# The first 24 expert tiles planned after twelve of sixteen pairs and begun within the last pairs' chain, with smaller padding

### What is the reference?

```python
h = _L0_tok_ref(x, ...)                       # 64 rows per image
h = jnp.concatenate([h, txt], axis=1)         # 192 rows per sequence
h = h + _L0_attn_ref(_layernorm(h), ...)
h = h + _L0_ffn_ref(_layernorm(h), ...)

def _L0_ffn_ref(x, router_w, w1, b1, w2, b2, gamma, beta):
    logits = xf @ router_w
    gate_vals, idx = jax.lax.top_k(logits, 2)
    gates = jax.nn.softmax(gate_vals, axis=-1)
    for e in range(8):
        h = jax.nn.relu(xf @ w1[e] + b1[e]) @ w2[e] + b2[e]
        y = _layernorm(xf + h, gamma[e], beta[e])
        out = out + jnp.sum(jnp.where(idx == e, gates, 0.0), axis=-1)[:, None] * y
```

### Which lines change?

The first 24 tiles are planned on DVE (`plan_early`) right after pair 11's slots. After twelve pairs at least 24 tiles are full, whatever the routing, so these are full tiles in rows that are already sent. The other 32 tiles are planned after pair 15 as before, over what is left, in six pieces that stand between DVE's steps of tiles 5 to 10.

```diff
-PADS = (COLS + G) // P
+EARLY, EARLY_PAIRS = 24, 12
+assert EARLY * G <= 2 * COLS * EARLY_PAIRS - NE * (G - 1)
...
-            def pad(p):
+            def pad(e):
                 sp.wait_ge(padi_made, 1)
-                for e in range(NE):
-                    row = sp.value_load(padi[0:1, e:e + 1], min_val=0, max_val=NE * CAP - PADS * P)
-                    sp.dma_start(sorted_d[bass.ds(row, PADS * P), :].rearrange("(p c) d -> p (c d)", c=PADS),
-                                 padrow[:, :, :].rearrange("p c d -> p (c d)")).then_inc(tails_sent, 16)
+                row = sp.value_load(padi[0:1, e:e + 1], min_val=0, max_val=NE * CAP - P)
+                sp.dma_start(sorted_d[bass.ds(row, P), :], padrow[:, 0, :]).then_inc(tails_sent, 16)
...
             load_weights(0)
             load_weights(1)
-            for p in range(PAIRS - 6, PAIRS):
+            for p in range(EARLY_PAIRS - 6, EARLY_PAIRS):
                 after_dma(sp, sent, p, 6)
-            sp.wait_ge(pads_sent, 16)
-            sp.wait_ge(tails_sent, 16 * NE)
...
             for g in range(6, GRID):
+                if g == EARLY:
+                    sp.wait_ge(plan_made, 2)
+                    for p in range(PAIRS - 6, PAIRS):
+                        after_dma(sp, sent, p, 6)
+                    sp.wait_ge(pads_sent, 16)
+                    sp.wait_ge(tails_sent, 16 * NE)
...
                 load(g)
                 load_weights(g)
+                if 0 <= g - PAD_AT < NE:
+                    pad(g - PAD_AT)
```

The loads of the first six tiles also wait until the pairs have left the buffers: rows for `pe_o` of pairs 6 to 11, weights for the scores of pairs 12 to 15 and for `pe_av` of pair 14. The banks become 6 for all transposes, 4/5 for every up, and 3 and 7 for down, so that two waits on PE tighten:

```diff
-                    after(pe, b_xs, nxt - 2)
+                    after(pe, b_xs, nxt - 1)
...
-                        after(pe, b_hid, cur - 2, FC, c + 1)
+                        after(pe, b_hid, cur - 1, FC, c + 2 - c % 2)
```

In the calls of the pairs the first steps are inserted on PE, ACT, DVE and POOL. On PE:

```diff
-            score(15, 5); weigh(15, 1); turn_x2(13); turn_context(15); route(13); turn_c(15); project(15); count(13)
-            turn_x2(14); route(14); count(14); turn_x2(15); route(15); count(15)
+            score(15, 5); weigh(15, 1); turn_x2(13); turn_context(15); route(13); turn_c(15); step_b(0, -1, -2)
+            project(15); step_b(1, 0, -1); count(13); turn_x2(14); step_b(2, 1, 0); route(14); step_b(3, 2, 1)
+            count(14); step_b(4, 3, 2); turn_x2(15); step_b(5, 4, 3); route(15); step_b(6, 5, 4); count(15)
```

On DVE, where `step_b(old, fin)` adds the residual to tile `old` and finishes tile `fin`, the new lines read:

```diff
+            step_b(0, -1); stats3(15); moments3(15); top8(14); lead(14); top_index(14); choices(14); onehot(14)
+            gates(14); step_b(1, 0); ranks(14); select(14); slots(14); step_b(2, 1); step_b(3, 2); top8(15); lead(15)
+            top_index(15); gates(15); choices(15); onehot(15); step_b(4, 3); ranks(15); select(15); slots(15)
+            step_b(5, 4); plan_counts(); step_b(6, 5); plan_experts(); step_b(7, 6); plan_rows(); step_b(8, 7)
+            plan_odd(); step_b(9, 8); plan_picks(); step_b(10, 9); plan_halves()
```

More of the change, by code:

```diff
@@ L45 @@
 WROW = F + FC * D + FC + 1 + 3 * D
+PAD_AT = 8
 FAR = 1.0e6
@@ L576, in gate_exp, with step_b @@
                 act.activation(gex[p % 2][:, :], gap[p % 2][:, :], ACT.Exp).then_inc(a_gex, 1)
+            def step_b(nxt, cur):
+                if 0 <= nxt < GRID:
+                    act.wait_ge(b_xt, nxt + 1)
+                    after(act, b_up, nxt - 2, 2)
+                    n = chunks(nxt) * P
+                    act.activation(xsT[nxt % 2][:, 0:n], bank[6][:, 0:n], ACT.Copy).then_inc(b_xs, 1)
+                if 0 <= cur < GRID:
+                    after(act, b_dn, cur - 2)
+                    n = chunks(cur) * P
+                    for c in range(FC):
+                        act.wait_ge(b_up, cur * 2 + c // 2 + 1)
+                        act.activation(hid[cur % 2][:, c, 0:n], bank[4 + c // 2][:, (c % 2) * G:(c % 2) * G + n],
+                                       ACT.Relu, bias=ws[cur % 6][:, AT_B1 + c:AT_B1 + c + 1]).then_inc(b_hid, 1)
             gexp(0); gexp(1); gexp(2); xnorm(0); gexp(3); xt(0); xnorm(1); hi(0); lo(0); xt(1); vcopy(0); gexp(4)
@@ L608, in _ @@
             gate_exp(12); context(15, 0); soft(15, 4); soft(15, 5); payload(13); context(15, 1); x2t(13); ct(15)
[L609 to L622, removed]
-                                       ACT.Relu, bias=ws[cur % 6][:, AT_B1 + c:AT_B1 + c + 1]).then_inc(b_hid, 1)
-            for t in range(-1, GRID):
+            step_b(0, -1); gate_exp(13); payload(14); step_b(1, 0); x2t(14); step_b(2, 1); gate_exp(14); step_b(3, 2)
+            payload(15); step_b(4, 3); x2t(15); step_b(5, 4); gate_exp(15)
+            for t in range(5, GRID):
                 step_b(t + 1, t)
@@ new lines, in _, with plan_counts @@
+            later = SLOTS - EARLY
+            full = ntl[:, 1, :]
+            def plan_counts():
+                after(dve, d_rank, PAIRS - 1, 2)
+                dve.tensor_tensor(cnt[:, :], base[PAIRS % 2][:, :], shift[:, 0:NE], ALU.subtract).then_inc(plan_step, 1)
+                dve.wait_ge(plan_step, 12)
+                dve.tensor_scalar(cnti[:, :], cnt[:, :], float(P - 1), None, ALU.add).then_inc(plan_step, 1)
+                dve.wait_ge(plan_step, 13)
+                for i in range(2):
+                    ins = dve.tensor_scalar(cntt[:, i, :], cnti[:, :], P.bit_length() - 1 + i, None, ALU.arith_shift_right)
+                ins.then_inc(plan_step, 1)
+                dve.wait_ge(plan_step, 14)
+                dve.tensor_copy(ntl[:, :, :], cntt[:, :, :]).then_inc(plan_step, 1)
+                dve.wait_ge(plan_step, 15)
+                dve.tensor_tensor_scan(cum[:, :], one8[:, :], full, float(EARLY), ALU.mult, ALU.add)
+                dve.scalar_tensor_tensor(out=step8[:, :], in0=full, scalar=-float(G), in1=apart[:, :], op0=ALU.mult,
+                                         op1=ALU.add).then_inc(plan_step, 1)
@@ L1191, in _ @@
             moments2(12); reduce_max(15, 5); top8(11); weight_y(12); denom(13); top_index(11); cnorm(13); choices(11)
[L1192 to L1194 removed]
+            lead(11); onehot(11); stats3(12); moments3(12); ranks(11); select(11); gates(11); slots(11); plan_early()
@@ L1198, in _ @@
-            slots(14); top8(15); lead(15); top_index(15); gates(15); choices(15); onehot(15); ranks(15); select(15)
-            slots(15)
-            after(dve, d_rank, PAIRS - 1, 2)
-            dve.tensor_tensor(cnt[:, :], base[PAIRS % 2][:, :], ecap[:, :], ALU.subtract).then_inc(plan_step, 1)
-            dve.wait_ge(plan_step, 1)
-            dve.tensor_scalar(cnti[:, :], cnt[:, :], float(P - 1), None, ALU.add).then_inc(plan_step, 1)
-            dve.wait_ge(plan_step, 2)
-            for i in range(2):
-                ins = dve.tensor_scalar(cntt[:, i, :], cnti[:, :], P.bit_length() - 1 + i, None, ALU.arith_shift_right)
@@ L1322, in _ @@
+            plan_odd(); step_b(9, 8); plan_picks(); step_b(10, 9); plan_halves()
+            for t in range(12, GRID + 2):
                 step_b(t - 1, t - 2)
```

376 lines of the change are left out of this document (209 added, 167 removed).

### What does the profiler show before the change?

How to read it: one execution, slowest core, us unless ns; L and a number is a source line. 1 busy time by engine, 2 the same in 40 slices (tenths; PEclk the granted TensorE clock), 3 DMA queues, 4 the chain that set the end, 5 groups by cost and what they waited for, 6 DMA issues and landing times.

```text
span 650.2 us, 15468 instructions
## 1 busy us (share of the span) xinstructions
PE 486.7 (75%) x4584; PEld 375.8 (58%) x4584; DVE 432.7 (67%) x1725; ACT 326.1 (50%) x734; POOL 354.9 (55%) x499
## 2 busy tenths in 40 slices
PE   1569677987877988787878630799999999998500
PEld 1446355554544655565545420699999999997400
DVE  6866667766555488867645534177777777777657
ACT  2175547655445567665545310355555555555244
POOL 5351123476642375756647674067777777778700
PEclk9698779897877899999878855799999999999955
DMA  4156555345345122223300044778888888878388
GB/s 135 48 146 177 135 145 133 86 109 139 90 137 133 56 68 80 63 64 100 100 26 28 26 160 171 236 231 264 268 273 256 274 271 253 279 251 280 107 326 256
DMA packets 77732, 103.66 MB, mean 159 GB/s; under 512 B 14334, under 2 KB 60705, under 8 KB 77650
## 3 DMA queue, kind: packets, MB, share of 16 engines
q1 hardware_dynamic: 70082, 89.22, 46.2%
q0 software_dynamic: 6416, 12.93, 5.6%
q10 hardware_dynamic: 1152, 0.52, 0.4%
HBM read 74.31 MB, written 34.45 MB: 167 GB/s over the span
## 4 chain that ended last, share of the span: by engine, by line
PE 31%; issue 24%; POOL 11%; SPq 11%; DVE 10%; DMA 8%; ACT 3%; another core or an unknown queue 1%; POOLq 0%; ACTq 0%; DVEq 0%
POOL expert_d L1464 8%; SPq L390 4%; PE avb L767 3%; PE avb L764 3%; DMA stack_d<-kq 3%; PE mbk L722 3%; DMA stk<-stack_d 3%; SPq L407 2%; PE sbk L749 2%; PE sbk L689 2%; PE sbk L896 2%; PE gen L791 2%; POOL sorted_d L1432 2%; PE gen L906 2%; PE mbk L896 2%
## 5 line engine op out<-in xcount | busy, mean ns | idle before, releaser
L1017 DVE TENSOR_REDUCE mx<-mbk 128x4 f32<-128x768 f32 x96 | 91.4, 952 | 64.7 <-PE mbk L722 48.4
L1464 POOL DMA_INDIRECT expert_d<-pexs,dest x103 | 108.5, 1053 | 26.5 <-issue 25.1
L1432 POOL DMA_INDIRECT sorted_d<-pay,slot x96 | 95.6, 996 | 49.5 <-issue 25.0
L548 ACT ACTIVATE pexs<-sbk 128x768 f32<-128x768 f32 x96 | 77.6, 808 | 49.3 <-PE sbk L749 41.1
L616 ACT ACTIVATE pexs<-gen 128x256 f32<-128x256 f32 (+1 forms) x56 | 20.5, 366 | 87.1 <-PE gen L888 81.9
L1459 POOL TENSOR_TENSOR rs<-ve,neghalf 128x2 f32<-128x2 f32 (+1 forms) x56 | 40.6, 725 | 37.4 <-DVE ve L1319 22.3
L722 PE MATMUL mbk<-stk 48*64 48x192 f16 (+1 forms) x512 | 36.5, 272 | 29.0 <-DVE mx L1017 15.5
L749 PE MATMUL sbk<-stk 49*64 49x192 f16 (+1 forms) x512 | 37.0, 270 | 19.1 <-ACT pexs L548 11.5
L1393 POOL TENSOR_TENSOR kept<-h,lnb 128x384 f32<-128x384 f32 x16 | 16.0, 1000 | 62.5 <-DVE h L992 62.5
L722 PEld LDWEIGHTS mbk<-stk 48*64 48x64 f16 (+1 forms) x512 | 13.6, 104 | 51.9 <-issue 38.5
L764 PE MATMUL avb<-pexs,vxs 128*32 128x192 f32 x512 | 40.7, 382 | 2.7 <-issue 2.7
(11 more groups left out here) (221 smaller groups left out, 1232.7 us busy)
## 6 DMA issues: line engine op xcount, KB each, us to landing
stk<-pack_d SPq DMA_DIRECT2D x38, 706.5 KB
pexs<-pack_d SPq DMA_DIRECT2D x18, 706.5 KB
stk<-stack_d SPq DMA_DIRECT2D x64, 144.0 KB
xn<-sorted_d SPq DMA_DIRECT2D x47, 132.0 KB
stack_d<-kq SPq DMA_DIRECT2D x16, 384.0 KB
pack_d<-in_w SPq DMA_DIRECT2D x16, 256.0 KB
stack_d<-kq SPq DMA_DIRECT2D x16, 192.0 KB
sorted_d<-padrow SPq DMA_DIRECT2D x8, 330.0 KB
```

What stands on the lines that cost most here:

```text
L548: act.activation(pex[p % 2][m][:, :, :], sbk[:, :, 0:COLS], ACT.Exp, scale=0.25).then_inc(a_pex, 1)
L1017: dve.tensor_reduce(dst, mbk[:, :, 0:COLS].rearrange("p h (c s) -> p h c s", c=2), AX.X, ALU.max).then_inc(d_mx, 1)
L1432: pool.indirect_dma_start(sorted_d[:, :], bass.IndirectOffsetOnAxis(ap=slot[p % 6][:, 2 * k + w:2 * k + w + 1], axis=0), pay[p % 6][:, k, ...
L1464: pool.indirect_dma_start(expert_d[:, :], bass.IndirectOffsetOnAxis(ap=dest[fin % 6][:, k:k + 1], axis=0), ye[fin % 4][:, k, :], None, bou ...
```

### What were the times without the change?

| | us |
|---|---|
| three runs | 649.28, 657.08, 657.23 (median 657.08) |
| the profiled execution | 651.72 |
| its span, first to last instruction | 650.2 |
| PE busy in the span | 486.7 (75%) |
| DVE busy | 432.7 (67%) |
| POOL busy | 354.9 (55%) |
| ACT busy | 326.1 (50%) |

### Did it help?

The changed kernel takes 632.14 us (median of four runs, 626.66 to 634.69) against 656.8 for the kernel before (649.28 to 657.23): a ratio of .9639, 95% interval .9544 to .9734. Two more measurements of the same code, beside their own runs of the kernel before, gave .9617 (.9544 to .969) and .9769 (.9662 to .9875). The forecast was 627 in a range of 611 to 645. The profiled execution took 631.17 us, 20.55 less than the 651.72 of before.

A forecast was written before the change was run, and what follows sets the result against it. PE bounds the expert tiles, so an earlier train shortens the end; PE alone would gain 36.6 us, but DVE and POOL limit it to 26.7: 651.72 - 26.7 = 625.0 profiled, forecast 627, range 611 to 645.

The forecast's parts named there:

- Early loads and plan: Before the first tile: early plan costs DVE 4.0 us; row loads land about 363.6, 3 us before PE's first tile step; cost 0.
- PE up to count(15): PE from project(15)'s end at 370.26: tile steps and pair work end at 397.0 if PE never waits and its clock is full.
- The pairs' pieces: PE's remaining pair work interleaved with the first tile steps after project(15), priced at 6.1 us.
- Rival B: PE's clock stays at half through the interleaved stretch: steps cost 20.6 us more, gain 16.0, time 638; chance .12.
- DVE and POOL at the start: After project(15): down(0) ends about 377.2, send(13, 2) at 384.7, POOL waits about 2.0 us; tile 7 stored at 431.7.
- From there it is never idle.: POOL after its wait for tile 1's root: 45.0 us of roots, scatters and sends without gaps, until tile 7 is stored.
- the forecast's path to down(13): POOL's root 8 at 429.1, then DVE until z(11) ends at 438.7, freeing down(13)'s bank; gain 26.7 us.
- the prediction's sign: Sign of being right: between 400 and 440 PE waits before down, on DVE's z, and DVE waits on POOL's root.
- The unknown of 5.88 us: Ranks(15) on DVE idled 5.88 us before the change, no releaser named; if repeated, taken as off the path: 0, up to 5.9.
- From down(13) on: Tile train after down(13): PE is the bound again at 3.73 us a tile, against POOL's 3.38 and DVE's 3.1.
- rival E: Single banks for up's halves make PE wait for ACT on every tile; at .81 us beyond the slack, 667; chance .04.
- Rival C: Each of POOL's 28 issues waits .42 us for a DVE operation: POOL 11.8 us later, time 639; chance .08.

### Why was the prediction right, and where it failed?

- *Early loads and plan.* Right: the plan took 3.7 us for 4.0, S(0) waited for no load, pair 11's rows were there. This is where most of the gain lies, which the prediction didn't say: without any interleaving down(13) came 17.0 and 19.5 us earlier after project(15), with it 19.0 to 21.9 (table).
- *PE up to count(15).* The number is right by luck: 397.0 expected for its end if PE waits for nothing, 397.9 measured. PE did wait, 1.18 us for ACT's payload, .31 at an up and 2.79 for onehot(15), 4.3 in all; and project(15) ended 1.1 us earlier. The pairs' pieces, priced at 6.1 from busy time at a clock of .59, took about 3.9: 397.9 - 369.1 - 4.3 - 20.6. The clock was 1.00 from 370 to 390, as forecast. Rival B (half the clock within the stretch) did not come there, but behind the hole at count(15): .52 from 408 to 413.
- *DVE and POOL at the start.* Right to a few tenths: down(0) ended at 377.5 for 377.2 (project(15) 1.1 early, 1.5 of waits behind it), send(13, 2) at 384.8 for 384.7, POOL then waited 1.61 us for 2.0. Tile 7 was stored at 433.2 for 431.7.
- *"From there it is never idle."* This step failed. POOL waited 2.61 us for DVE at root 5 and 1.50 at root 8. Its own work came to 42.7 us (384.8 to 433.2 less the three waits) for the 45.0 priced, which hides part of that; DVE came late at root 8 because z of tile 8 waited for a hold-up, and at root 5 it had waited 3.45 us before z of tile 5 with no releaser named. Nor did the forecast's path to down(13), from POOL's root over DVE's z of tile 11, decide: that z ended at 440.71, 4 us before down(13). PE's waits between 400 and 440 lie before transposes and up, not before down as the prediction's sign had it.
- *The unknown of 5.88 us.* This is the term that was mis-placed: "it falls on sends of pair 15 and the later pads, which the forecast has off the path". It came again, but not only on ranks(15): it holds up whatever result of PE is due, here also the copies of tiles 7 and 11 and z of tiles 5 and 8, and on the copies PE itself depends. With the lower clock after each hole, down(13) came at 444.75 instead of 438.7. That is the whole difference: a gain of 20.7 instead of 26.7. The prediction named down(13) after 445 as the sign that its forecast falls: 444.75 just missed it, and the second profile of the same kernel has 445.85. The time lies within the range although another limit set it.
- *From down(13) on.* Right: 3.73 us a tile, PE 40.00 of 40 us busy from 440 to 480. No wait of PE for ACT there, so the single banks of up (rival E) cost nothing in the steady train. Within the hold-ups they did: PE waited 1.56 and .67 us at up(7) and 1.52 at up(11) until relus of the tile before had ended.
- *Rival C, and the Trainium skill's rule in "SBUF — State Buffer".* POOL's issues took .95 to 1.16 us throughout the stretch in which DVE was dense (.96 and 1.11 in the rows above), as in before. The rule's stall doesn't show here. But the rule names two-port operations only, so the prediction's "every issue" read more into it than it says, and no row tells which of DVE's operations here are such. This is no test of the rule.

The median's forecast of 627 was 5 us low, the profiled execution's 625.0 6.2 low.

### What carries over to other kernels?

Ask first what a late start waits for, then what to fill it with: here planning and loading the first tiles from rows long sent gave 17.0 and 19.5 us without interleaving, against 19.0 to 21.9 with it, and the elaborate interleaving of four engines' lists nothing that could be told from no difference. A smaller transfer on a chain gains nothing while its issue takes nearly as long and stands in the chain: eight small writes spanned 11.55 us on SP where eight large ones spanned 12.90. And a wait that the trace of before can't name belongs on the path in the sum, wherever it happens to fall in that trace, until something shows that it stays there.

### What was not expected of the hardware?

Results of PE can reach ACT and DVE 5 us or more after the instructions are recorded, several at the same moment (402.80 and 402.82, 427.78 and 427.81), and in the changed kernel at the same two places in three executions; the first made ACT idle 4.99, 8.76 and 5.73 us. In the dense stretch from 440 to 480 PE shows no such gap. Their cause stays open: 64 transposes ahead in PE's code didn't move them, and 25 tiny matmuls put into one were themselves recorded over 8.2 us instead of 1.3, in one profile. Not tried was to make count(15) out of fewer matmuls.
